# Splitting adj h straight out of PSUM and adding the bias behind the attention, in a two-layer graph kernel

## The edit

The bias addition and the column copies behind adj h are gone. ACT takes the high part and DVE the low part of all 258 columns straight out of the bank, so the bank is held until the low part is written; q and k are then the sum of the two parts' last columns, one small addition for all four blocks. Behind the attention DVE multiplies by the reciprocal of the sum without a clamp, and two new instructions add the bias, now one value for each partition, and clamp; then comes the residual's addition. The calls on all engines are put in another order: in the start adj h comes ahead of the first block of the w_lang product and the loads follow that; in a step some calls move by a few places.

```diff
-        bm_rows = sb("bm_rows", [128, C])
+        bm_col = sb("bm_col", [128, CB])
-        hab = sb("hab", [128, 2, C])
-        ha_hi, ha_lo = sb("ha_hi", [128, NB, C], fp32r), sb("ha_lo", [128, NB, C], fp32r)
+        ha_hi, ha_lo = sb("ha_hi", [128, NB, CE], fp32r), sb("ha_lo", [128, NB, CE], fp32r)
...
             def ha_high(p, b, j):
                 act.wait_ge(s_num, 4 * p + 2 * b)
-                act.wait_ge(s_hab, 8 * p + 4 * b + j + 1)
-                copy(ha_hi[:, j], hab[:, j % 2]).then_inc(s_hahi, 1)
+                act.wait_ge(s_ha, 8 * p + 4 * b + j + 1)
+                copy(ha_hi[:, j], L0_BANK[j % 2][:, 0:CE]).then_inc(s_hahi, 1)
...
                 else:
-                    pe.wait_ge(s_hab, 8 * p + 4 * b + j - 1)
-                    pe.wait_ge(s_qk, 8 * p + 4 * b + j - 1)
+                    pe.wait_ge(s_halo, 8 * p + 4 * b + j - 1)
...
             def start():
-                ml_block(0)
                 adj_h(0, 0, 0)
                 adj_h(0, 0, 1)
                 adj_h(0, 0, 2)
                 adj_h(0, 0, 3)
                 q_row(0, 0)
                 v_turn(0, 0)
+                ml_block(0)
                 ml_block(1)
                 ml_block(2)
-                ml_block(3)
                 total(0, 0)
...
             def step(i, ahead):
                 p = i + 1
                 adj_h(p, 0, 0)
+                adj_h(p, 0, 1)
                 h2_transpose(i, 2, True)
-                adj_h(p, 0, 1)
                 h2_transpose(i, 3, True)
...
                 rz_turn(p, 0)
+                attend(i, p, 0, 0, True)
+                attend(i, p, 0, 1, True)
                 adj_h(p, 1, 0)
                 adj_h(p, 1, 1)
-                attend(i, p, 0, 0, True)
-                attend(i, p, 0, 1, True)
+                k_transpose(i - 1, 1)
                 adj_h(p, 1, 2)
                 adj_h(p, 1, 3)
                 gram_lang(i, 0, True)
-                k_transpose(i - 1, 1)
                 q_row(p, 1)
...
-            def ha_take(p, b, j):
-                n = 8 * p + 4 * b + j + 1
-                dve.wait_ge(s_ha, n)
-                if p == 0 and j == 0:
-                    dve.wait_ge(s_bm, 16)
-                if n > 2:
-                    dve.wait_ge(s_halo, n - 2)
-                dve.tensor_copy(qk[:, b, j], L0_BANK[j % 2][:, C:CE]).then_inc(s_qk, 1)
-                dve.tensor_tensor(hab[:, j % 2], L0_BANK[j % 2][:, 0:C], bm_rows[:], ALU.add).then_inc(s_hab, 1)
-
             def ha_low(p, b, j):
                 dve.wait_ge(s_hahi, 8 * p + 4 * b + j + 1)
-                minus_hi(ha_lo[:, j], hab[:, j % 2], ha_hi[:, j]).then_inc(s_halo, 1)
+                if j == 0:
+                    dve.wait_ge(s_qk, 2 * p + b)
+                minus_hi(ha_lo[:, j], L0_BANK[j % 2][:, 0:CE], ha_hi[:, j]).then_inc(s_halo, 1)
+
+            def qk_sum(p, b):
+                dve.wait_ge(s_halo, 8 * p + 4 * b + 4)
+                dve.tensor_tensor(qk[:, b], ha_hi[:, :, C:CE].bitcast(fp32), ha_lo[:, :, C:CE].bitcast(fp32), ALU.add
+                                  ).then_inc(s_qk, 1)
...
-                dve.scalar_tensor_tensor(out=x1[:, b, o], in0=SUM_BANK[o][:], scalar=0.0, in1=rz_row[:, b],
-                                         op0=ALU.max, op1=ALU.mult).then_inc(s_y, 1)
+                dve.scalar_tensor_tensor(out=x1[:, b, o], in0=SUM_BANK[o][:], scalar=1.0, in1=rz_row[:, b],
+                                         op0=ALU.mult, op1=ALU.mult).then_inc(s_y, 1)
...
             def residual(p, b):
                 n = 2 * p + b
                 dve.wait_ge(s_y, 2 * n + 2)
+                if n == 0:
+                    dve.wait_ge(s_bm, 16)
+                for o in range(CB):
+                    dve.tensor_scalar(x1[:, b, o], x1[:, b, o], bm_col[:, o:o + 1], 0.0, ALU.add, ALU.max).then_inc(s_relu, 1)
+                dve.wait_ge(s_relu, 2 * n + 2)
                 dve.tensor_tensor(x1[:, b], x1[:, b], x_in[:, b], ALU.add).then_inc(s_x1, 1)
```

More of the change, by code:

```diff
@@ L280, in start @@
                 load(0, 0)
+                load_ae()
+                load(0, 1)
+                load_weight(1, 0)
                 load_weight(2, 0)
-                load_ae()
+                load_adj()
+                load_scalars()
                 load_weight(2, 1)
+                load_weight(3, 1)
+                load_weight(0, 0)
+                load_weight(1, 1)
                 load_bm()
[L285 to L289, removed]
+                load_weight(0, 1)
                 load_weight(3, 0)
-                load_adj()
-                load_weight(0, 1)
                 ahead_load(1, 0)
@@ L609, in start @@
                 ha_high(0, 0, 2)
-                weight_high(1, 0)
-                tl_high(0)
+                ha_high(0, 0, 3)
+                weight_high(2, 1)
                 columns(0, 0)
-                h_make(0, 1)
-                weight_high(1, 1)
                 p_high(0, 0, 0)
                 p_high(0, 0, 1)
+                weight_high(0, 0)
+                p_high(0, 0, 2)
+                p_high(0, 0, 3)
+                tl_high(0)
+                weight_high(1, 1)
                 tl_high(1)
+                h_make(0, 1)
+                weight_high(0, 1)
+                weight_high(3, 0)
+                gate_exps()
                 tl_high(2)
[L619 to L624, removed]
+                weight_high(3, 1)
                 rz_rows(0)
-                weight_high(3, 1)
                 ha_high(0, 1, 0)
                 ha_high(0, 1, 1)
+                ha_high(0, 1, 2)
+                ha_high(0, 1, 3)
                 columns(0, 1)
+                wov_high(0)
                 p_high(0, 1, 0)
+                wov_high(1)
+                tl_high(3)
                 keep_copy(0, 0)
-                ha_high(0, 1, 2)
-                wov_high(0)
-                wov_high(1)
                 p_high(0, 1, 1)
-                tl_high(3)
                 p_high(0, 1, 2)
+                tg_high(0)
                 wov_high(2)
-                ha_high(0, 1, 3)
+                tg_high(1)
                 p_high(0, 1, 3)
-                tg_high(0)
+                h_make(1, 0)
                 rz_rows(1)
-                h_make(1, 0)
                 ha_high(1, 0, 0)
@@ L646, in start @@
                 ha_high(1, 0, 1)
-                tg_high(1)
-                columns(1, 0)
[L649 to L658, removed]
+                ha_high(1, 0, 2)
+                ht_high(0, 0)
+                wov_high(3)
+                tg_high(2)
+                ht_high(0, 1)
+                ha_high(1, 0, 3)
+                h2_make(0, 1)
+                tg_high(3)
+                ht_high(0, 2)
+                ht_high(0, 3)
+                columns(1, 0)
+                z_high(0, 0, 0, s_zl)
+                keep_copy(0, 1)
                 p_high(1, 0, 0)
@@ L661, in start @@
                 p_high(1, 0, 2)
+                z_high(0, 0, 1, s_zl)
+                p_high(1, 0, 3)
+                h_make(1, 1)
                 rz_copy(1, 0)
-                ht_high(0, 3)
-                p_high(1, 0, 3)
+                v_high(0, 0, False)
+                z_high(0, 0, 2, s_zl)
                 ha_high(1, 1, 0)
@@ L667, in start @@
                 ha_high(1, 1, 2)
-                z_high(0, 0, 0, s_zl)
+                ha_high(1, 1, 3)
+                z_high(0, 0, 3, s_zl)
                 columns(1, 1)
-                z_high(0, 0, 1, s_zl)
-                z_high(0, 0, 2, s_zl)
-                ha_high(1, 1, 3)
+                v_high(0, 1, False)
+                v_high(0, 2, False)
+                half_lang(0, 0)
                 p_high(1, 1, 0)
-                v_high(0, 0, False)
-                z_high(0, 0, 3, s_zl)
+                z_high(0, 1, 0, s_zg)
                 p_high(1, 1, 1)
+                half_lang(0, 1)
+                z_high(0, 1, 1, s_zg)
                 p_high(1, 1, 2)
-                v_high(0, 1, False)
                 p_high(1, 1, 3)
[L680 to L684, removed]
                 rz_copy(1, 1)
-                z_high(0, 1, 1, s_zg)
-                keep_copy(0, 1)
+                z_high(0, 1, 2, s_zg)
                 h_make(2, 0)
-                z_high(0, 1, 2, s_zg)
+                z_high(0, 1, 3, s_zg)
+                rn_copy(0)
+                v_high(0, 3, False)
                 h2_make(1, 0)
-                z_high(0, 1, 3, s_zg)
-                v_high(0, 3, False)
-                rn_copy(0)
                 ht_high(1, 0)
                 ht_high(1, 1)
+                h2_make(1, 1)
                 half_grav(0, 0)
-                h2_make(1, 1)
                 half_grav(0, 1)
@@ L701, in step @@
                 p = i + 1
+                ha_high(p, 0, 0)
                 ht_high(i, 2)
+                ha_high(p, 0, 1)
                 ht_high(i, 3)
-                ha_high(p, 0, 0)
-                ha_high(p, 0, 1)
+                ha_high(p, 0, 2)
+                ha_high(p, 0, 3)
```

(263 more changed lines are left out.)

184 lines of the change are left out of this document (68 added, 116 removed).

## What the kernel has to compute

```python
def layer0(h, wq, wk, adj, bm):
    q = einsum('c,bcn->bn', wq, h); k = einsum('c,bcn->bn', wk, h)
    scores = q[:, None, :] + k[:, :, None]
    att = softmax(leaky_relu(scores, 0.01), axis=-1)
    agg = einsum('bcn,bmn->bcm', h, att)
    return relu(einsum('oc,bcm->bom', adj, agg) + bm[None, :, None])

h = relu(layernorm(x));  x = x + layer0(h, wq, wk, adj, bm)
h = relu(layernorm(x))
z_l, z_g, v = h @ W_lang.T, h @ W_grav.T, h @ W_V.T
A_l = relu(normalised z_l @ its transpose) * not_eye
A_g = exp(-squared distances of z_g / (2 sigma^2)) * not_eye
K = gate * row_norm(A_l * adj) + (1 - gate) * row_norm(A_g * adj)
x = x + (K @ v) @ W_O.T
```

## Where the time went without the edit

| | before |
|---|---|
| time, median of 3 (lowest, highest) | 1135.35 us (1129.85, 1137.58) |
| profiled execution: time, span | 1131.36 us, 1129.5 us |
| granted TensorE clock, mean | 0.997 |
| busy: PE, PEld, DVE, ACT, POOL | 1097.1, 949.3, 956.8, 560.0, 304.5 us |
| chain that ended last: PE, DVE, DMA, ACT | 90%, 5%, 3%, 1% |
| PE busy in 56 to 84 us | 24.51 of 28 us |
| PE busy in the last 30 us | 20.81 of 30 us |

### Profiler output for the unedited kernel

The page is one execution under the profiler, slowest core; times in us unless marked ns, Lnnn a source line. Parts: engine busy times, 40 slices in busy tenths (PEclk is TensorE's granted clock), DMA queues, the critical chain, the costliest instruction groups (busy, mean ns, idle before and its releaser), DMA issues.

```text
span 1129.5 us, 19794 instructions
## 1 busy us (share of the span) xinstructions
PE 1097.1 (97%) x6345; PEld 949.3 (84%) x6345; DVE 956.8 (85%) x3009; ACT 560.0 (50%) x1134; POOL 304.5 (27%) x361
## 2 busy tenths in 40 slices
PE   5989999999999999999999999999999999999996
PEld 4778888888888888888888888988888888888885
DVE  6986888988888889888888988889898888988745
ACT  5553555545355454545446454544635555463432
POOL 2231323222222332223233222322322232231101
PEclk9999999999999999999999999999999999999999
DMA  6000111010111101111011101101111110111000
GB/s 209 19 29 19 39 48 57 29 48 29 49 57 34 63 37 47 30 47 57 29 50 45 57 30 48 57 29 47 48 50 37 48 57 29 48 38 39 20 38 37
DMA packets 27534, 51.56 MB, mean 46 GB/s; under 512 B 2420, under 2 KB 3240, under 8 KB 27432
## 3 DMA queue, kind: packets, MB, share of 16 engines
q1 hardware_dynamic: 27432, 50.30, 13.5%
HBM read 33.43 MB, written 16.87 MB: 45 GB/s over the span
## 4 chain that ended last, share of the span: by engine, by line
PE 90%; DVE 5%; DMA 3%; ACT 1%; issue 1%; SPq 0%; ACTq 0%; DVEq 0%
PE bank L798 28%; PE bank L800 27%; PE bank L799 27%; PE bank L862 2%; DMA x_in<-x_dram 2%; PE bank L956 2%; PE bank L889 2%; PE bank L989 1%; DVE bn L1219 1%; DVE ht_lo L1206 1%; DMA rn_line<-rn_turned 1%; PE bank L804 0%; DMA k_f<-adj_ext_dram 0%; DVE hab L1243 0%; PE bank L838 0%
## 5 line engine op out<-in xcount | busy, mean ns | idle before, releaser
L360 POOL TENSOR_TENSOR p_sum<-p_f 128x512 f32<-128x512 f32 x32 | 45.6, 1424 | 423.8 <-DVE p_f L1287 423.8
L798 PE MATMUL bank<-ht_hi,z_hi 128*128 128x256 f32 x512 | 147.4, 288 | 0.0
L800 PE MATMUL bank<-ht_hi,z_lo 128*128 128x256 f32 x512 | 144.8, 283 | 0.0
L799 PE MATMUL bank<-ht_lo,z_hi 128*128 128x256 f32 x512 | 144.7, 283 | 0.0
L434 ACT ACTIVATE z_hi<-bank 128x512 fp32r<-128x512 f32 x128 | 74.9, 585 | 83.8 <-PE bank L800 81.6
L346 POOL TENSOR_TENSOR rstd<-var,minus_half 128x2 f32<-128x2 f32 x64 | 45.6, 712 | 254.9 <-DVE var L1233 254.9
L1206 DVE TENSOR_TENSOR z_lo<-bank,z_hi 128x512 fp32r<-128x512 f32 x128 | 87.5, 684 | 22.0 <-ACT z_hi L434 21.2
L798 PE MATMUL bank<-wov_hi,ht_hi 128*128 128x512 f32 x256 | 103.0, 403 | 0.0
L800 PE MATMUL bank<-wov_hi,ht_lo 128*128 128x512 f32 x256 | 100.9, 394 | 0.0
L798 PE MATMUL bank<-p_hi,ha_hi 128*128 128x512 f32 x256 | 100.2, 392 | 0.1
L799 PE MATMUL bank<-wov_lo,ht_hi 128*128 128x512 f32 x256 | 100.1, 391 | 0.0
(11 more groups left out here) (167 smaller groups left out, 3100.5 us busy)
## 6 DMA issues: line engine op xcount, KB each, us to landing
x_in<-x_dram SPq DMA_DIRECT2D x32, 512.0 KB, 3.9
out_dram<-keep SPq DMA_DIRECT2D x30, 512.0 KB, 2.8
rz_row<-rz_line SPq DMA_DIRECT2D x30, 256.0 KB, 3.1
rows<-rn_line SPq DMA_DIRECT2D x15, 256.0 KB, 3.8
p_f<-w_lang_dram SPq DMA_DIRECT2D x2, 512.0 KB, 5.3
keep<-w_v_dram SPq DMA_DIRECT2D x2, 512.0 KB, 10.7
h<-w_grav_dram SPq DMA_DIRECT2D x2, 512.0 KB, 11.0
x<-w_o_t_dram SPq DMA_DIRECT2D x2, 512.0 KB, 10.9
```

What stands on the lines that cost most here:

```text
L360: pool.tensor_tensor(p_sum[:], p_f[:, 0], p_f[:, 1], ALU.add).then_inc(s_part, 1)
L798: pe.matmul(o, a_hi, b_hi, start=first, stop=False)
L799: pe.matmul(o, a_hi, b_lo, start=False, stop=False)
L800: return pe.matmul(o, a_lo, b_hi, start=False, stop=last)
```

## On the chip

Change in run time: +0.3%.

| | before | after |
|---|---|---|
| time, median of 20 (lowest, highest) | 1133.54 us (1128.83, 1137.58) | 1135.78 us (1134.57, 1140.06) |
| ratio to before, 95% interval | | 1.003 (1.0018 to 1.0042) |
| profiled execution: time, span | 1131.36, 1129.5 us | 1135.61, 1133.9 us |
| busy: PE, DVE, ACT, POOL | 1097.1, 956.8, 560.0, 304.5 us | 1102.2, 934.5, 566.3, 319.3 us |

The change makes the kernel slower by 0.3%, some 2 to 3.5 us, although DVE is relieved of 22.3 us. The profiled execution of before was one of its quicker ones, so the spans differ by more (4.4 us) than the medians do. TensorE is busy for 5.1 us more, with the same matmuls.

The account below looks back on a forecast made before the run. The prediction took TensorE to bound the kernel, with DVE counting only in the start. Its terms summed as -3 + 1 = -2 us, giving 1133 us, between 1126 and 1141, with 0.82 for within 1%.

Parts of the forecast that it names:

- the change leaves TensorE's instructions as they are, only in another order: TensorE, whole kernel: same instructions reordered, so savings on DVE, ACT or POOL count only where TensorE waited; idle 32.4 us.
- TensorE bounds the kernel, and DVE's savings are off its path: Long middle: TensorE busy 386.49 of 388 us, DVE 339.99; DVE falls about 21 us to 935, nearly all off the path.
- The price of 0.705 us: DVE: each of 64 new additions with clamp priced like the other tensor_scalar of 128x512, 45.1 us in all.
- The start: First 28 us: DVE savings give 1 to 3 us back; first h at about 11.5 us, 0 to 2 us lost.
- The end: Last part of the kernel: stays within 0.5 us.
- The strongest way to the other side: Behind adj h: bank released about 0.4 us later, x1 1.4 us later; 0.8 us wait in each of 15 steps, 1147 us.

## Review

### Why the forecast of a small gain was wrong

The forecast was 1133.0 us, 2 us less than the 1135.35 us known then, most likely within 1%; the kernel came out at 1135.78 us against 1133.54 in the same runs, slower by 0.3% (1.0018 to 1.0042). The time lies in the range and within 1%; the direction is wrong.

**The main cause.** The smaller bias tile, the tile that was dropped and the wider blocks of ha move most tiles in SBUF, and some of TensorE's matmuls then follow each other more slowly. TensorE is the limit and busy for 99.4% of the middle, the stretch from 112 to 500 us (385.59 of 388 us), so this goes into the time undiminished: a regular step (one pair's layer 1 beside the next pair's layer 0, 14 of them measured from mark to mark) takes 66.70 us and not 66.37, in all 4.6 us. With the bias tile and the blocks of ha in the changed kernel padded and nothing else touched, the step took 66.32 us and the kernel 0.9969 of before (0.9953 to 0.9984); as it is it takes 1.003. Conversely, the kernel before with the blocks of ha 1088 bytes apart, all calls the same, was slower at 1.0027 (1.0003 to 1.005), with a step of 66.64 us. Set against each other, the first two ratios (0.9969 / 1.003 = 0.994) make these paddings worth about 6 us. What the change would be worth with every tile at its old place isn't shown, since the padded places are a third set: the attention is slower in them than before (0.2317 against 0.2276 us a matmul) and the product with the weights wov, called the v product here, quicker (0.2282 against 0.2300).

**The step that failed**: "the change leaves TensorE's instructions as they are, only in another order". That is true of what they compute, and I took it to mean that they cost the same. The matmuls of the attention came every 0.2320 us in place of 0.2276, those of the v product every 0.2328 in place of 0.2300: 48 of each make 0.21 and 0.13 us a step, 14 steps make nearly 5 us, and the other groups nearly cancel. The same slowing came without any new order: in the kernel before, ha's wider blocks alone brought the attention to 0.2316 us, and an unused tile of 32 bytes alone brought the v product from 11.21 to 11.36 us a step. My sum was a gain of 2 us and had no term for this.

The Trainium skill ("SBUF — State Buffer", section "Operand start alignment") says that an operand has only to start at a multiple of its element's size, and adds that this is about legality and not speed. All tiles here obey it, and the trace shows paces of 0.2276 to 0.2335 us for matmuls of 512 columns, so the caveat matters.

**TensorE bounds the kernel, and DVE's savings are off its path**: right. DVE fell from 956.8 to 934.5 us, close to the 935 forecast, and the middle gained nothing by it. That the total fits is luck in part: the new additions with clamp took 0.481 us each and not 0.705, 28.0 us in all and not 45.1, while the low parts of p rose from 85.8 to 104.9 us and p itself fell from 85.0 to 66.3. The price of 0.705 us was a mean of two kinds. In the trace of before 79 of the 128 instructions that make p, the attention's weights, ran while POOL ran nothing and took 0.54 us each; the 49 that overlapped a POOL instruction took 0.97 on average. In the changed kernel the new order lets more of the low parts of p overlap POOL, 47 in place of 6, at 1.07 us on average against 0.68 alone. None of the 64 new additions overlapped POOL. This is read from the times of the instructions; no run tested it.

**The start**: right in its direction, its size not shown. I had 1 to 3 us back and 0 to 2 lost, and the sum took the top of the first and the middle of the second, -3 + 1. The first matmul waited until 12.8 us, not 11.5 as I estimated; TensorE was then idle for 1.9 us from 28 to 84 us and not for 5.8. The first mark, TensorE's first transposition of r_norm, came at 123.07 us and not at 123.85. But with the same order of calls and paddings alone it came at 121.96 and 124.90 in the changed kernel, and at 124.79 and 125.74 in variants of before, so 0.8 us of one execution is within what it varies by.

**The end**: from the last mark on, 73.86 us against 73.80, as forecast.

**The strongest way to the other side**, a bank released later that makes TensorE wait in each step: it doesn't happen in the regular steps, and the time isn't 1147 us. It does in a few. DVE's first work in a step is the statistics of an input that may still be on its way, and the low parts of ha, which now release the bank, stand behind it; the waits behind adj h are 3.2 us in all against 2.5. With the statistics moved behind the low parts these waits fell to 0.3 us, but q's maximum came later and the kernel took 1167.31 us. With TensorE's old order of steps in the changed kernel it took 1297.80 us; there the waits behind adj h were 13.9 us, and those for the low parts of z and v 66.9 us. So the way named was a real one but small here; that the new order of calls is what keeps it small wasn't tested by itself.

**What stays open**: which property of a tile's place sets the pace. A multiple of 64 bytes isn't enough: in two kernels that differ only in the spacing of ha's blocks, the tiles ht_hi and ht_lo of the v product start 448 bytes farther on in one than in the other, a multiple of 64, and its pace was 0.2282 and 0.2335 us. Part of the slower pace, that of the attention, remained in the padded kernel as well. What the new order of calls does to TensorE's pace with all tiles in place is open too.

### What to carry to other kernels

When one engine is busy for 99% of a stretch, the pace of its instructions is a term of the sum: compare the distance between starts of the same matmul, and the length of a whole step between two marks, since neither busy time nor the list of waits shows a loss of 0.5%. A change that resizes, adds or drops a tile moves all tiles allocated behind it; before judging it by tenths of a per cent, run it with one or two paddings, and the kernel before too. A mean duration can be two kinds in one: price a new instruction by those that run as it will. Work that may wait for a DMA shouldn't stand in an engine's order ahead of work that releases a PSUM bank, unless what it delays in turn costs more, which here it did.

### What the runs showed of the hardware

- The pace of back-to-back matmuls of 512 fp32r columns, at the same granted clock, was between 0.2276 and 0.2335 us, and changed by up to 2.3% when tiles moved in SBUF by 32 to 512 bytes.
- A group of matmuls right behind a transposition lost about 0.085 us at its first matmul (0.32 us to the next start in place of 0.23), with no idle time shown. Attention groups behind other matmuls lost nothing.
- A tensor_scalar over 128x512 from SBUF to SBUF took 0.481 us with addition and clamp, and 0.560 or 0.705 us on average in the making of p, with the same instruction in both kernels. Where no POOL instruction ran beside it, it took 0.54 us in both (0.53 to 0.55); where one did, 0.61 and 0.97 on average. In one variant of each kernel in which only tiles moved, both means were the same to 0.001 us.
- TensorE's order of the kernel before under the changed kernel's order on the other engines cost 14.6%, by new waits and a mean granted clock of 0.96 in place of 0.995; either kernel with its own orders was within 0.3% of the other.
